# Ten score tiles in the front, and another order of the work in each engine's queue

## The diff under test

The first ten score tiles (all of unit 0 and two of unit 1) and their row maxima are placed behind the steps f1_c, var4, mul4, at_qk and at_v of batches 2 and 3 in the front. On TensorE and VectorE the first chunk of sorted rows is turned ahead of the last output of the attention, and on VectorE the last residual and its scaling move to positions 0 and 1 of the experts. On GpSimd both scatters of the first half come behind the maxima of the last unit, and the two gathers of a half are issued together at positions 26 and 49. The steps of layer 3 and those of the second half's routing move to later positions. The arithmetic is the same. Empty lines of the diff are left out.

```diff
@@ -42,6 +42,10 @@
+EARLY = {(s, b): 2 * i + b - 2 for i, s in enumerate(("f1_c", "var4", "mul4", "at_qk", "at_v")) for b in (2, 3)}
 NGR = B // 2
 GT = 2 * NT
@@ -54,9 +58,9 @@
-L3_AT = {("um", -1): 7, ("ft", -1): 12, ("uv", -1): 14, ("pj", -1): 15}
+L3_AT = {("um", -1): 9, ("ft", -1): 14, ("uv", -1): 16, ("pj", -1): 17}
 for _b in range(B):
-    _at = (27, 29, 49, 50)[_b]
+    _at = (30, 34, 50, 54)[_b]
     for _i, _s in enumerate(("comb", "st6", "n6", "c_im", "c_re", "c_sum", "var7", "mul7")
                             + (("h0", "h1", "h2", "h3") if _b < 2 else ("h",)) + ("proj", "var8", "mul8")):
         L3_AT[_s, _b] = _at + _i
@@ -521,6 +525,10 @@
                 b, g = u // NG, u % NG
                 n = 8 * u + i
                 jj, qt = i % 2, i // 2
+                if n == 0:
+                    pe.wait_ge(S["at_r1"], at(1, 2))
+                    pe.wait_ge(S["at_va"], 2)
                 if i == 0 and g == 0:
                     pe.wait_ge(at_rows[b], 16 * (14 if b < 2 else 26))
                     if b < 2:
@@ -608,11 +616,9 @@
             def attention():
                 pe.wait_ge(S["at_r1"], at(B - 1, 2))
                 pe.wait_ge(S["at_va"], B)
-                for i in range(8):
-                    score_tile(0, i)
-                for i in range(8):
-                    score_tile(1, i)
-                    if i == 1:
+                for n in range(len(EARLY), 16):
+                    score_tile(n // 8, n % 8)
+                    if n == max(len(EARLY), 9):
                         turn_max(0)
                 for u in range(NU):
                     b, g = u // NG - 1, u % NG
@@ -642,6 +648,7 @@
                             logits(b)
                 for half in range(2):
                     weigh(NU - 1, 3, half)
+                turn_rows(0)
                 turn_out(NU - 1)
                 turn_x4(B - 1)
@@ -765,8 +772,9 @@
             for step, b in FRONT:
                 front(step, b)
+                if (step, b) in EARLY:
+                    score_tile(EARLY[step, b] // 8, EARLY[step, b] % 8)
             attention()
-            turn_rows(0)
             for i in range(N_POS):
                 if i < N_BLK:
                     up(i)
@@ -776,11 +784,11 @@
                     turn_h(i - 1)
                 if i in TURN_AT:
                     turn_rows(TURN_AT[i])
-                if i == 0:
+                if i == 2:
                     turn_x5(B - 1)
-                if i == 1:
+                if i == 3:
                     logits(B - 1)
-                if i == 5:
+                if i == 7:
                     count(1)
                 for step, b in L3:
                     if L3_AT[step, b] == i:
@@ -987,11 +995,11 @@
                     silu(i)
                 if 1 <= i < N_BLK + 1:
                     keep_h(i - 1)
-                if i == 0:
+                if i == 2:
                     put_x5(B - 1)
-                if i == 1:
+                if i == 4:
                     router_exp(B - 1)
-                if i == 3:
+                if i == 5:
                     phase_tables()
                 for step, b in L3:
                     if L3_AT[step, b] == i:
@@ -1210,9 +1218,7 @@
                      ALU.pow).then_inc(S["rstd_set"], 1)
             def layer3(step, b):
-                if step == "comb":
-                    fetch_rows(b)
-                elif step == "st6":
+                if step == "st6":
                     norm_rows(6, b)
                 elif step == "c_im":
                     bk, n = TURN_IN["n6", b]
@@ -1247,19 +1253,23 @@
                     norm_rows(5, u // NG - 1)
                 if u in (9, 13):
                     rows_so_far(u // 4 - 2)
-                if u >= 14:
-                    sort_rows(u - 14)
-            norm_rows(5, B - 1)
-            tables_arg()
+            for b in range(2):
+                sort_rows(b)
             for i in range(N_POS):
-                if i == 3:
+                if i == 0:
+                    norm_rows(5, B - 1)
+                    tables_arg()
+                if i == 5:
                     for b in (2, 3):
                         rows_so_far(b)
-                if i == 5:
+                if i == 8:
                     for b in (2, 3):
                         sort_rows(b)
-                if i == 6:
+                if i == 9:
                     tables()
+                if i in (BLK + 3, N_BLK + 3):
+                    for b in (2 * (i // N_BLK), 2 * (i // N_BLK) + 1):
+                        fetch_rows(b)
                 for step, b in L3:
                     if L3_AT[step, b] == i:
                         layer3(step, b)
@@ -1497,7 +1507,7 @@
                 for u in range(-2, NU):
                     b, g = u // NG - 1, u % NG
                     for i in range(8):
-                        if u + 2 < NU:
+                        if u + 2 < NU and 8 * (u + 2) + i >= len(EARLY):
                             maxima(u + 2, i)
                         if i == (2 if u < 0 else 3) and u >= -1 and u + 1 < NU:
                             max_row(u + 1)
@@ -1514,9 +1524,8 @@
                             route(b)
                         if u == 12 and i == 5:
                             slots(0)
+                keep_rows(0)
                 out_rows(NU - 1)
-                residual(B - 1)
-                scale_rows(5, B - 1)
             def last_scales():
@@ -1709,8 +1718,9 @@
             for step, b in FRONT:
                 front(step, b)
+                if (step, b) in EARLY:
+                    maxima(EARLY[step, b] // 8, EARLY[step, b] % 8)
             attention()
-            keep_rows(0)
             for i in range(N_POS):
                 if i < N_BLK:
                     gated(i)
@@ -1718,16 +1728,20 @@
                     keep_y(i - 2)
                 if i in TURN_AT:
                     keep_rows(TURN_AT[i])
+                if i == 0:
+                    residual(B - 1)
                 if i == 1:
+                    scale_rows(5, B - 1)
+                if i == 4:
                     route_scores(B - 1)
-                if i == 2:
+                if i == 5:
                     route(B - 1)
-                if i == 5:
+                if i == 8:
                     slots(1)
-                if i == 6:
+                if i == 9:
                     last_scales()
-                if 7 <= i < 12:
-                    last_weights(i - 7)
+                if 9 <= i < 14:
+                    last_weights(i - 9)
                 for step, b in L3:
                     if L3_AT[step, b] == i:
                         layer3(step, b)
```

## The computation

```python
x = layernorm(x + retention(x))            # layer 0, scans along the rows
x = layernorm(x + channel_mix(x))
x = layernorm(x + gated_recurrence(x))     # layer 1, complex scan
x = layernorm(x + sqrt((x@cos)**2 + (x@sin)**2))
# layer 2: attention, 16 heads of 8 features
energy = einsum('nhqd,nhkd->nhqk', q, k)
attn = softmax(energy / sqrt(8), axis=3)
x = layernorm(x + einsum('nhql,nhld->nhqd', attn, v))
# layer 2: experts, 2 of 8 for each row, width 344
probs = softmax(xf @ router_w);  w, idx = top_k(probs, 2)
h = silu(xf @ w_gate[e]) * (xf @ w_up[e])
out = out + combine[:, e:e+1] * (h @ w_down[e])
x = layernorm(x + out)
x = layernorm(x + phazor_convolution(x))   # layer 3, complex scan
x = layernorm(x + bitlinear(relu(bitlinear(x) + ...)**2))
```

## The kernel as it stood

| | before |
|---|---|
| time, median of 3 (us) | 712.43 (712.32 to 717.13) |
| profiled execution: its time / its span (us) | 715.09 / 713.2 |
| granted TensorE clock, mean | 0.86 |
| busy TensorE / weight load / VectorE | 519.8 / 246.7 / 421.6 us |
| busy ScalarE / GpSimd | 328.1 / 174.7 us |
| chain that ended last, by engine | PE 50%, DVE 23%, ACT 9%, issue 7%, POOL 7%, DMA 2% |

### One profiled run, no edit

One profiled execution on the slowest core, in us unless ns is written; L12 is line 12 of the kernel. 1 busy time (PEld: TensorE's weight loads), 2 busy tenths in 40 slices (PEclk: granted clock), 3 DMA queues, 4 the chain that ended last, 5 costly groups with the idle time before them and its releaser, 6 DMA issues.

```text
span 713.2 us, 8571 instructions
## 1 busy us (share of the span) xinstructions
PE 519.8 (73%) x2860; PEld 246.7 (35%) x2860; DVE 421.6 (59%) x792; ACT 328.1 (46%) x584; POOL 174.7 (25%) x321
## 2 busy tenths in 40 slices
PE   5798738637749999989988876899755888600394
PEld 2243213213302223313322234678543555500242
DVE  3234994896398889879889234763236342214621
ACT  3429636633616887757766664234311232200031
POOL 5600000006001011111112708384452200154301
PEclk9999878869957999989999898999956999955598
DMA  8800000007504320000000130133110000110000
GB/s 314 298 2 1 0 0 0 1 12 103 62 1 76 68 45 2 3 2 2 3 3 6 49 108 0 34 107 80 42 44 16 0 16 16 57 33 26 0 0 30
DMA packets 30514, 29.62 MB, mean 42 GB/s; under 512 B 4536, under 2 KB 27128, under 8 KB 29960
## 3 DMA queue, kind: packets, MB, share of 16 engines
q1 hardware_dynamic: 27272, 23.29, 12.3%
q0 software_dynamic: 3200, 5.78, 3.4%
HBM read 13.20 MB, written 9.18 MB: 31 GB/s over the span
## 4 chain that ended last, share of the span: by engine, by line
PE 50%; DVE 23%; ACT 9%; issue 7%; POOL 7%; DMA 2%; POOLq 0%; SPq 0%; DVEq 0%; ACTq 0%
PE bank L573 8%; DVE tiles L1282 7%; PE two L683 7%; PE bank L561 6%; DVE mx L1487 5%; PE bank L700 3%; POOL QS L1201 3%; PE two L532 3%; PE bank L406 2%; DVE tiles L1279 2%; ACT tiles L920 2%; PE bank L691 2%; PE bank L759 2%; DVE tiles L1287 1%; PE bank L763 1%
## 5 line engine op out<-in xcount | busy, mean ns | idle before, releaser
L920 ACT ACTIVATE tiles<-bank 128x512 f32<-128x512 f32 x256 | 141.3, 596 | 67.6 <-PE bank L561 66.6
L1487 DVE TENSOR_REDUCE mx<-two 128x2 f32<-128x1024 f32 x128 | 152.0, 1217 | 21.4 <-PE two L532 21.1
L573 PE MATMUL bank<-tiles,VA 128*32 128x256 f32 x1024 | 86.4, 412 | 0.1
L1282 DVE TENSOR_TENSOR tiles<-tiles 128x512 f32<-128x512 f32 (+2 forms) x96 | 61.9, 684 | 31.7 <-ACT tiles L967 15.8
L683 PE MATMUL two<-gu,KS 128*128 x184 | 68.1, 496 | 5.5 <-DVE KS L1644 5.0
L406 PE MATMUL bank<-wa,tiles 128*128 128x128 f32 x116 | 21.2, 312 | 51.7 <-DVE tiles L1287 47.5
L1282 DVE TENSOR_TENSOR hs<-sgs,two 128x344 f32<-128x344 f32 x46 | 23.5, 510 | 58.5 <-ACT sgs L934 58.3
L700 PE MATMUL bank<-dn,hT 128*128 (+1 forms) x276 | 41.8, 290 | 18.1 <-DVE tiles L1636 11.3
L700 PEld LDWEIGHTS bank<-dn,hT 128*128 128x128 f32 (+1 forms) x276 | 40.1, 203 | 30.2 <-issue 23.4
L561 PE MATMUL bank<-tiles 51*128 51x512 bf16 x128 | 45.3, 415 | 6.4 <-ACT tiles L920 5.5
L561 PE MATMUL bank<-QS,KS 51*128 51x512 bf16 x128 | 46.2, 404 | 4.6 <-ACT tiles L920 4.6
(11 more groups left out here) (361 smaller groups left out, 886.0 us busy)
## 6 DMA issues: line engine op xcount, KB each, us to landing
tiles<-tiles SPq DMA_DIRECT2D x48, 64.0 KB
gu<-in_gu SPq DMA_DIRECT2D x2, 1376.0 KB, 13.3
xs<-fcT SPq DMA_DIRECT2D x10, 256.0 KB, 4.3
QS<-xs SPq DMA_DIRECT2D x7, 256.0 KB, 3.8
dn<-in_dn SPq DMA_DIRECT2D x1, 1536.0 KB, 15.2
QS<-tiles SPq DMA_DIRECT2D x24, 64.0 KB
KS<-tiles POOLq DMA_DIRECT2D x24, 64.0 KB, 5.6
ys<-tiles SPq DMA_DIRECT2D x6, 256.0 KB, 2.2
```

The source lines that it names most:

```text
L573: mm = pe.matmul(bank[6][32 * j:32 * j + 32, q0:q0 + L // 2], VA[b][:, c:c + 32], PT[kt % 2][j][:, q0:q0 + L // 2], start=(kt == 0 and hal ...
L920: act.activation(PT[(i // 4) % 2][i % 4], bank[4 + i % 2][:, :], ACT.Exp, scale=float(HD) ** -0.5).then_inc(S["at_p"], 1)
L1282: return dve.tensor_tensor(out, a, b_, op)
L1487: dve.reduce_max(dst, two[i % 2][:, :, :], AX.X).then_inc(S["at_max"], 1)
```

## On the chip

The kernel now needs 3.7% less time.

| | before | after |
|---|---|---|
| time, median (us) | 713.27 (712.32 to 717.13, 4 runs) | 687.61 (684.48 to 690.02, 4 runs) |
| ratio, 95% interval | | 0.963 (0.957 to 0.968) |
| profiled execution: its time / its span (us) | 715.09 / 713.2 | 688.62 / 686.7 |
| granted TensorE clock, mean | 0.86 | 0.88 |

What follows compares the result with a forecast made beforehand. The prediction took three seams, where one engine waits for a chain of short instructions while ready work is held behind it, to bound the time. With the tail, 5 + 6 + 11 + 8 = 30 us off 712.4 gave 682 us, range 668 to 698.

Steps and rivals of the forecast that it cites:

- The return of the first half's rows: Experts' first half: gathers issued together and results asked for later cut VectorE's 16.3 us of waiting for rows; 11 us gained.
- The start of the attention: Before the first exponential: ten score-tile reductions moved into the front, counted as half hidden there; 5 us gained.
- The end of the attention: Between weighing and first expert product: residual, statistics and scaling now come behind that product; 6 of 8 us gained.
- The tail: Last gathers: batch 3's can start near 633, 6 us earlier, and batch 2 need no longer wait for it; 8 us.
- The way to the other side: Front stretched by 12 us, last-layer batches in sequence 14 us more, rows 14 us late: near 722 us; slower 0.04.

## Review

### Why the prediction was right, and in which terms it wasn't

The kernel became faster because two waits became shorter: VectorE's for the gathered rows of the experts' first half and the norm behind them (16.3 us before, 5.4 after), which is the largest cause, and ScalarE's before the first exponential of the attention (16.61 us before, 8.70 after). The work itself hardly changed (TensorE is busy 519.8 us in both, VectorE 421.6 and 419.2).

The prediction summed four terms: 5 us at the start of the attention, 6 at its end, 11 for the gathered rows of the first half, 8 in the tail; 30 in all, 682 us. The measured 687.61 us, 25.7 us less than before, lies within its range. Two terms came out near their size and two did not; that the sum misses by only 4 us is in part luck, since the start gave more than forecast where the end of the attention gave next to nothing.

- **The return of the first half's rows (forecast 11 us): right.** With the joint gather and the later joins both undone the kernel took 696.6 and 697.0 us in two runs, some 9 us more than the changed kernel (0.975 of the kernel before, against 0.963). In the traces the stretch from expert block 29 to the last gather took 111.0 us before, 110.7 with both undone and 95.1 to 100.4 in four kernels that keep both. Up to 5 us of this is TensorE's clock and not the change (0.95 of full speed in the 95.1, 0.88 in the 100.4); at like clock, 0.88 and 0.87, it is 100.4 against 110.7. It needs the pair: with each gather issued at its own join again VectorE waits 11.2 us for batch 1's rows (694.75 us), with the joins early again 10.1 us for rows and norm (693.99 us); kept together the waits are 5.4 us, where they were 16.3. The prediction named what is left: batch 0's norm queues behind the second gather. Its statistics end at 513.70, GpSimd begins the norm at 517.89, and VectorE waits 5.0 us. The Trainium skill, PSUM — Partial Sum Buffer, section "Engine vs sequencer instructions", calls the queues of ScalarE, VectorE and GpSimd strict first-in, first-out; the trace agrees, with those 4.2 us in which the norm was ready and gather issues ran.

- **The start of the attention (forecast 5 us, "half" of the ten reductions hidden): right, a little low.** With no score tiles in the front the kernel took 696.46 us, some 8 us more; in the traces the first exponential comes 33.1 us behind the last step that both kernels do alike with them, 39.3 us without. Ten reductions of 1.22 us are 12.2 us, of which 6.2 found room.

- **The end of the attention (forecast 6 of the 8 us between weighing and first product): the step that failed.** The product did start 5 us earlier. But the residual, the statistics and the scaling weren't removed: they stand on the chain behind the first product now, from 425.24 us, and the first eight blocks took 26.6 us in place of 23.0. With only this part undone the kernel took 689.04 us, at the same ratio (0.963): worth nothing that was measured, and 1.5 us by the traces. The prediction counted the time at the seam and not the place where the work went. About 1.9 of the 3.6 us lie between blocks 7 and 8, where the changed kernel's TensorE was granted 0.51 of its clock from 446.5 to 450 us, after a wait of 2.62 us (six products in 1.65 us against 0.93); whether the moved work brings that about stays open.

- **The tail (forecast 8 us): 3.8 in the profiled run, and as far as the traces show by one of its two reasons alone.** The prediction had the gather of batch 3 start 6 us sooner, and batch 2 no longer wait for it. The first came, 10.2 us behind batch 2's gather where it was 16.7, and gained nothing: batch 3's join still ran 28.3 us behind the first issue, before 28.2, since it now stands behind batch 2's scans; and with batch 3 one position behind batch 2 the join came 6.8 us sooner, yet the kernel took 685.73 us, at the same ratio (0.963). The second came in part: batch 2's scaling began 21.3 us behind the first issue, where it was 30.5. It would be sooner still, but its norm stands behind the second gather: its statistics end at 615.35 us, the norm begins at 620.13. The prediction saw this price for batch 0 and not for the tail. The size of 8 us was not wrong at like clock: where the 16 matmuls of the last feed-forward product ran at the upper level (median 592 ns), the tail was 90.2 us before and, in the kernel that has these steps as changed and only the joins of batches 0 and 1 early again, 82.5. In the profiled run of the changed kernel they ran mostly at the lower (median 1061 ns), and its tail was 86.4 us. Why the clock was low there stays open.

The way to the other side, 722 us, didn't come: the front did not stretch by 12 us, the scattered rows were turned at 419.77 right behind the last weighing, and batches four positions apart did not cost 14 us more in the tail (82.5 us, against 83.2 with batches one apart, at like clock).

Undone one by one, the early tiles and the pair of gathers and joins answer for some 17 of the 26 us. The rest wasn't undone: by the traces 3.8 us lie in the tail and 2.2 between the first exponential and block 29, of which 1.5 are the end of the attention; what share the later scatter and the later routing positions have in it stays open.

### What to carry to other kernels

Work that is moved off a seam has a price where it lands: look at which engine is in the loop there, and count its duration again before the seam's time is booked as gain. A gather that is issued earlier and a join that is asked for later pay as a pair (some 9 us here), while one alone mostly moves the wait (with either one taken back, 6 to 7 of the 9 us were gone). The small step that the next stage needs may be worth placing between the two gathers of a queue: it waited 4.2 us behind the second one in the first half and 4.8 in the tail, but no run tried it. That rows can be joined earlier (6.8 us here) shortens the end only if the join, and not the work of its neighbours, sets it. And before a stage of two single traces is compared, look whether its matmuls ran at the same clock.

### What the runs showed of the hardware

The work ahead of the step f1_ri of batch 2 in the front is the same in all eight kernels (the one before, the changed one and the six with a part undone or moved), yet that step starts between 173.9 and 178.3 us, and the start goes with the granted clock of TensorE. The first 170 us of the earliest, in which the last residual stood ahead of the experts again, and of the latest, in which batch 3 stood one position behind batch 2 (window, length, busy time of PE, PEld, DVE, ACT and POOL with counts, then the clock, DMA share and GB/s):

```profile
0.00:170.00 170.00, 115.76 (x251) 49.82 (x252) 111.15 (x176) 89.55 (x140) 29.69 (x97) 0.87 0.24 73
```

```profile
0.00:170.00 170.00, 116.32 (x241) 49.66 (x242) 107.43 (x171) 89.11 (x138) 27.50 (x93) 0.84 0.22 71
```

At 0.84 it starts at 178.0 and 178.3, at 0.85 at 176.0 and 176.4, at 0.86 at 175.0 to 175.5, at 0.87 at 173.9. Terms of under 4 us therefore have to be read from stretches between like events, not from times since the start, and even such a stretch moves with the clock: with the same steps from block 29 on to the last gather, 95.1 us at 0.95 and 100.4 at 0.88.

In the tail TensorE's clock is at the lower of its levels, 1.2 GHz, while it waits for the gather. A window of the tail before, and the like one after:

```profile
623.00:651.00 28.00, 0.00 (x0) 0.00 (x0) 3.53 (x16) 0.00 (x0) 16.68 (x18) 0.50 0.14 38
```

```profile
600.00:628.00 28.00, 1.09 (x4) 0.71 (x4) 8.43 (x24) 0.60 (x1) 18.79 (x20) 0.50 0.16 47
```

The granted clock is 0.50 in both, with four matmuls at most. What it costs shows where the tail's large products fall on either side of a change of level: the same 16 matmuls of 128x512 took a median of 592 ns each in the kernel before and 1061 ns in the changed one, and with the steps of the tail placed alike, tails of 82.4 to 88.1 us were measured, at a granted clock of 0.71 down to 0.64.
